# Second output stage of an attention and feed-forward layer: eight residual tiles loaded ahead into free weight space, transposed loads ahead of the first weight's last pieces

## What was changed

In the second output stage the residual tiles 6 to 13 leave the ring. They get buffers `px` of their own in the place of the projection weight `pw`, and their loads are issued as soon as the M stage has read that weight for the last time (`pe_m` at 32). The loads of ring tiles 0 to 5 move behind the transposed loads of z2. The w1 pieces 8 to 15 are issued after all eight transposed loads of the first chunk have landed, instead of after the matrix-vector products and the scores.

```diff
--- before.py
+++ after.py
@@ -64,7 +64,8 @@
               + [("T", 0, 8), ("O", 0, 0), ("O", 0, 1), ("T", 0, 9), ("O", 0, 2)]
               + [unit for i in range(6) for unit in (("O", 0, 3 + i), ("T", 0, 10 + i))]
               + [("O", 0, m) for m in range(9, 16)]
-              + [("T", 1, k) for k in range(16)] + [("O", 1, m) for m in range(16)])
+              + [("T", 1, k) for k in range(16)] + [("O", 1, m) for m in (0, 1, 2, 3, 4, 5, 14, 15)])
+EARLY_X = range(6, 14)
 UNIT = {unit: u for u, unit in enumerate(RING_UNITS)}
 
 
@@ -136,6 +137,7 @@
         ring = [sb(f"ring{i}", [128, 1024], F32, OFF_RING + 4096 * i) for i in range(6)]
         xin_off = [(OFF_ZT if i < 8 else OFF_P - 32768 if i < 12 else OFF_TM - 49152) + 4096 * i for i in range(16)]
         xin = [sb(f"xin{i}", [128, 1024], F32, xin_off[i]) for i in range(16)]
+        px = [sb(f"px{i}", [128, 1024], F32, OFF_P + 4096 * i) for i in range(8)]
         rbb = sb("rbb", [128, 1024], F32, OFF_RB)
         b2b = sb("b2b", [128, 1024], F32, OFF_RB)
         nwb = sb("nwb", [128, 1024], F32, OFF_NW)
@@ -226,6 +228,7 @@
         d_x1st = [E(nc.semaphore(f"d_x1st{i}")) for i in range(4)]
         d_z2st = [E(nc.semaphore(f"d_z2st{i}")) for i in range(2)]
         d_z2cm = [E(nc.semaphore(f"d_z2cm{i}")) for i in range(2)]
+        d_px = [E(nc.semaphore(f"d_px{i}")) for i in range(8)]
         d_xh = [E(nc.semaphore(f"d_xh{i}")) for i in range(NX)]
         d_out = [E(nc.semaphore(f"d_out{i}")) for i in range(NX)]
         d_xin = [E(nc.semaphore(f"d_xin{i}")) for i in range(16)]
@@ -309,10 +312,11 @@
                 s.dma_start(out=z2scr[128 * g:128 * (g + 1), :], in_=z2b[g % 2][:]).then_inc(d_z2st[g % 2], 16)
 
             def out_stores(b):
-                u = UNIT["T", 0, 8] + 6 if b == 0 else UNIT["O", 1, 6]
+                u = UNIT["T", 0, 8] + 6 if b == 0 else UNIT["O", 1, 14]
                 for m in range(16):
                     g = 16 * b + m
-                    last = min(UNIT["O", b, min(m + 1, 15)] + 6, UNIT["O", b, 15])
+                    last = UNIT["O", 0, min(m + 1, 15)] + 6 if b == 0 else UNIT["O", 1, 14] + m - 1
+                    last = min(last, UNIT["O", b, 15])
                     while u <= last:
                         load(u)
                         u += 1
@@ -335,7 +339,7 @@
             s.wait_ge(S["g_rb"], 16)
             s.wait_ge(S["v_x1"], 16)
             s.dma_start(out=rbb[:, 256:512], in_=pbg_h).then_inc(S["d_pb"], 16)
-            for u in range(UNIT["T", 1, 6], UNIT["O", 1, 6]):
+            for u in range(UNIT["T", 1, 6], UNIT["O", 1, 0]):
                 load(u)
             s.wait_ge(S["g_zt"], 24)
             s.wait_ge(d_z2st[0], 128)
@@ -343,6 +347,11 @@
             load_z2cm(0, range(4))
             s.wait_ge(S["pe_s"], 16)
             load_z2cm(0, range(4, 8))
+            for u in range(UNIT["O", 1, 0], UNIT["O", 1, 14]):
+                load(u)
+            s.wait_ge(S["pe_m"], 32)
+            for m in EARLY_X:
+                s.dma_start(out=px[m - 6][:], in_=x_tile(16 + m)).then_inc(d_px[m - 6], 16)
             out_stores(1)
             s.wait_ge(S["g_rb"], 32)
             s.dma_start(out=b2b[:], in_=b2b_h).then_inc(S["d_b2"], 16)
@@ -1175,8 +1184,13 @@
 
             def residual(b, m):
                 g = 16 * b + m
-                u = UNIT["O", b, m]
-                landed(a, u)
+                if b == 1 and m in EARLY_X:
+                    a.wait_ge(d_px[m - 6], 16)
+                    src = px[m - 6]
+                else:
+                    u = UNIT["O", b, m]
+                    landed(a, u)
+                    src = ring[u % 6]
                 if m == 0:
                     a.wait_ge(S["pe_n"], 16 * (b + 1))
                     a.wait_ge(S["v_a12"], b + 1)
@@ -1184,7 +1198,7 @@
                 if m >= 4:
                     a.wait_ge(d_x1st[g % 4], 64 * b + 16 * (m // 4))
                     a.wait_ge(S["a_z2"], g - 3)
-                a.activation(out=xo[g % 4][:], in_=ring[u % 6][:], func=AF.Identity, bias=A2[:, g:g + 1],
+                a.activation(out=xo[g % 4][:], in_=src[:], func=AF.Identity, bias=A2[:, g:g + 1],
                              scale=A1[:, g:g + 1]).then_inc(S["a_tl"], 1)
 
             def std2(g):
@@ -1420,11 +1434,10 @@
                 if k % 2 == 0:
                     load_w1(k // 2)
                 centre(1, k)
+            g_.wait_ge(d_z2cm[0], 128)
             g_.wait_ge(S["pe_mv"], 2)
-            for i in range(8, 12):
-                load_w1(i)
             g_.wait_ge(S["pe_s"], 16)
-            for i in range(12, 16):
+            for i in range(8, 16):
                 load_w1(i)
             g_.wait_ge(S["d_rbb"], 32)
             add_row(1, 0)
```

## The program it belongs to

```python
h   = layernorm(x)                       # x: (16, 2048, 1024) float32
qkv = (layernorm(h)*norm_w + norm_b) @ qkv_w.T + qkv_b
w   = softmax(einsum('ncq,nck->nqk', q, k * 2048**-0.5), axis=2)   # 1024 x 1024 per sequence
x1  = x + (einsum('nqk,nck->ncq', w, v) @ proj_w.T + proj_b + h)
z2  = layernorm(x1)
g   = fix8(pwlin_gelu(fix8(z2 @ w1 + b1)))   # w1: 1024 x 4096, rounded to multiples of 2**-8
out = x1 + fix8(g @ w2 + b2)                 # w2: 4096 x 1024
```

## The kernel as it stood

| what | value |
|---|---|
| median of 3 runs | 1332.67 us (1331.65 to 1335.35) |
| profiled execution, its own time | 1332.81 us |
| its span on the slowest core | 1330.1 us |
| spans of the eight cores | 1324.9 to 1330.1 us |
| PE busy | 1304.4 us (98%) |
| DVE busy | 1027.8 us (77%) |
| ACT busy | 815.1 us (61%) |
| POOL busy | 576.5 us (43%) |
| DMA | 149.14 MB, mean 112 GB/s |

### Its profile

How to read it: one execution, slowest core, us unless ns; L and a number is a source line. 1 busy time by engine, 2 the same in 40 slices (tenths; PEclk the granted TensorE clock), 3 DMA queues, 4 the chain that set the end, 5 groups by cost and what they waited for, 6 DMA issues and landing times.

```text
span 1330.1 us, 22031 instructions; the slowest of 8 cores (1324.9 to 1330.1 us)
## 1 busy us (share of the span) xinstructions
PE 1304.4 (98%) x6270; PEld 595.0 (45%) x6270; DVE 1027.8 (77%) x1685; ACT 815.1 (61%) x1303; POOL 576.5 (43%) x413
## 2 busy tenths in 40 slices
PE   6999999999999998999999999999999999999998
PEld 3444454444444443444444444444444444444443
DVE  7466755633257898988988898898898888889884
ACT  5326634615157887676666666667667676666760
POOL 5624676548057210444444443444434434443440
PEclk9999999999999999999999999999999999999999
DMA  9996589699988892200310220130031022002003
GB/s 280 172 226 168 167 217 280 227 239 235 168 225 313 162 177 67 72 24 17 89 55 17 57 72 17 37 107 17 17 91 54 17 57 72 19 30 80 16 17 111
DMA packets 85435, 149.14 MB, mean 112 GB/s; under 512 B 40724, under 2 KB 41020, under 8 KB 85316
## 3 DMA queue, kind: packets, MB, share of 16 engines
q1 hardware_dynamic: 78100, 121.51, 30.5%
q0 software_dynamic: 6912, 25.17, 11.7%
q10 hardware_dynamic: 304, 1.06, 0.5%
HBM read 122.52 MB, written 41.97 MB: 124 GB/s over the span
## 4 chain that ended last, share of the span: by engine, by line
PE 86%; DVE 5%; issue 3%; DMA 3%; ACT 1%; DVEq 0%; POOL 0%; ACTq 0%; SPq 0%; POOLq 0%
PE pf L667 30%; PE pf L697 17%; PE pf L680 15%; PE pf L556 5%; PE pf L384 4%; PE pf L420 4%; PE pf L446 3%; PE pf L498 3%; PE pf L540 2%; DVE gb L1019 1%; PE pf L519 1%; DMA z2scr<-z2b 1%; DVE rbits L1032 1%; DVE mx L839 1%; DMA rbb<-rbscr 1%
## 5 line engine op out<-in xcount | busy, mean ns | idle before, releaser
L1450 POOL TENSOR_TENSOR gb<-gb,ga 128x512 f32<-128x512 f32 x224 | 323.0, 1442 | 476.0 <-ACT gb L1222 476.0
L1032 DVE SCALAR_TENSOR_TENSOR rbits<-ga,gb 128x512 int32<-128x512 f32 x256 | 288.4, 1126 | 0.8
L1212 ACT ACTIVATE kb<-pf,b1x 128x512 int32<-128x512 f32 x256 | 174.9, 683 | 182.8 <-PE pf L667 182.0
L680 PE MATMUL pf<-w2a,yt 128*128 128x512 bf16 x1024 | 256.9, 379 | 7.3 <-ACT yt L1230 5.4
L697 PE MATMUL pf<-w2b,yt 128*128 128x512 bf16 x1024 | 252.5, 379 | 0.1
L667 PE MATMUL pf<-z2cmA,w 128*128 128x512 bf16 x1024 | 242.2, 381 | 0.0
L667 PE MATMUL pf<-z2cmB,w 128*128 128x512 bf16 x1024 | 241.9, 379 | 0.0
L1027 DVE SCALAR_TENSOR_TENSOR gb<-rbits,gb 128x512 f32<-128x512 int32 x256 | 225.1, 879 | 0.0
L1221 ACT ACTIVATE ga<-kb 128x512 f32<-128x512 int32 x256 | 159.8, 624 | 74.7 <-DVE rbits L1032 72.1
L1222 ACT ACTIVATE gb<-kb,c 128x512 f32<-128x512 int32 x256 | 181.4, 709 | 0.0
L1009 DVE TENSOR_SCALAR rbits<-kb 128x512 int32<-128x512 int32 x256 | 111.2, 434 | 82.8 <-ACT kb L1212 80.3
(11 more groups left out here) (108 smaller groups left out, 1090.9 us busy)
## 6 DMA issues: line engine op xcount, KB each, us to landing
ring<-xs SPq DMA_DIRECT2D x48, 512.0 KB, 5.9
ring<-xt_h SPq DMA_DIRECT2D x32, 512.0 KB, 12.8
x1scr<-xo SPq DMA_DIRECT2D x32, 512.0 KB, 5.0
xh<-x1scr SPq DMA_DIRECT2D x64, 256.0 KB, 2.7
ys<-xh SPq DMA_DIRECT2D x64, 256.0 KB, 2.0
z2scr<-z2b SPq DMA_DIRECT2D x32, 256.0 KB, 3.7
w<-w_h POOLq DMA_DIRECT2D x16, 512.0 KB, 12.9
xin<-xs SPq DMA_DIRECT2D x15, 512.0 KB, 13.4
```

Source lines behind the costliest of these rows:

```text
L680: mm = t.matmul(bank(tt), y_tile(c, ft, tt), w2[0][:, ft, :], start=(ft == 0), stop=(ft == 31))
L1032: v.scalar_tensor_tensor(out=rbits[n % 5][:], in0=ga[n % 3][:], scalar=256.0, in1=gb[n % 3][:], op0=ALU.mult, op1=ALU.add).then_inc(S["v_h ...
L1212: a.activation(out=kb[n % 3][:], in_=bank(h_bank(n)), func=AF.Identity, bias=b1x[:, n % 32:n % 32 + 1], scale=256.0).then_inc(S["a_k"], 1)
L1450: g_.tensor_tensor(out=gb[n % 3][:], in0=gb[n % 3][:], in1=ga[n % 3][:], op=ALU.subtract).then_inc(S["g_d"], 1)
```

## Forecast, written ahead of the run

TensorE was taken as busy through the second output stage except three stops, 2.33 us; the later two were to give 1.0 us and the first to stay: 1332.7 - 1.0 = 1331.7 us, within 1328.5 to 1337.5 us.

## On the chip

New time over old: 1.0179, so slower.

The changed kernel took 1362.07 us in the median of seven executions (1341.96 to 1409.3 us), the kernel before 1331.59 us beside it; the ratio is 1.0179, 95% interval 1.0143 to 1.0215. In a second comparison, on another chip, the same two kernels took 1341.2 and 1331.93 us, ratio 1.0068 (1.0051 to 1.0085). The two comparisons differ because in six of the seven executions of the first one two or more cores of a die showed a mean granted clock of about 0.975 or less (in the profiled one two cores, for some 150 us), which came in one execution of four in the second; without it the change costs 9 to 10 us, with it about 30 us.

The account below looks back on a forecast made before the run.

Parts of the forecast that it names:

- What bounds the kernel there: Second output stage: TensorE works from 373 to 431 us without a long break, and the feed-forward part follows without a gap.
- three short stops: TensorE in the second output stage waits 1.05, 0.80 and 0.48 us for VectorE to empty a PSUM pair, 2.33 us together.
- The gain: Second output stage: eight loads, 4.2 MB, leave the traffic, so slow stores land sooner and 1.0 us is won.
- the two later stops: TensorE's 0.80 and 0.48 us waits in the second output stage, behind slow stores; 1.28 us should shrink to about 0.3 us.
- as cancelling at the bias row, so the 1.05 us stay: Before the output stage: added dense traffic and sooner transposed loads balance, leaving TensorE's first stop at 1.05 us.
- The other side, as named: Bias row crowded by w1 pieces and eight tiles: TensorE stops 7.4 us longer at third tile, about 1340 us; slower 0.20.
- the two hops of the row: The bias row's store, 7.03 us, and broadcast, 7.82 us, together 14.85 us, which nothing hides; the first sum starts at 377.4 us.

## Review

### Why the prediction was wrong

The prediction was 1331.7 us, a gain of 1.0 us, with 0.20 for slower; measured were 1341 us where no cores ran at a lower clock for long, and 1362 us in the median of the first comparison. The main cause is the late bias row, which now travels beside the last w1 pieces and the eight tiles: its broadcast took 13.45 us instead of 7.82 on the core compared (core 0), TensorE stopped 7.05 us instead of 1.05 ahead of the third tile of the second output stage, and a stop of 6.12 us made by itself in the kernel before cost 7 us (1341.19 against 1334.15 us).

*What bounds the kernel there: right.* The prediction took TensorE as busy throughout the stage but for three short stops, with the feed-forward part right behind, so that a late first sum makes the kernel longer. On the core compared, the feed-forward part starts 7.94 us later. Its parts are 7.05 - 1.05 = 6.00 us of stop; about 2.2 us at half clock after it (17 matmuls from 388.15 to 394 us, 5.85 us, where at full clock, 64 in 13.81 us, they take 3.7); 0.88 us by which the first tile began later (374.03 against 373.15 us); less 1.28 us of later stops that went: 7.8 us. The span of this core grew by 8.7 us.

*The gain: quicker stores were right, what they are worth was not shown.* With eight loads out of the stage its stores were to land sooner and the two later stops, 0.80 and 0.48 us, to shrink by 1.0 us. On the same core the median time to landing in this stage fell from 5.1 to 2.9 us for an x1 store and from 3.7 to 2.1 us for a z2 store; with a stop made by itself and no transfer moved it stayed at 5.6 and 4.0 us. The two stops vanished, but on this core they vanished with that stop alone as well, so the run of the change does not show that the quicker stores removed them.

*The step that failed: the prediction took the new traffic ahead of the stage and the quicker transposed loads "as cancelling at the bias row, so the 1.05 us stay".* They did not cancel: the 1.05 us became 7.05. The transposed loads did get through sooner: the last was issued by 340 us instead of 370 us. But the last w1 pieces, which now wait for them, were issued from 344 to 360 us instead of from 326 to 342 us, and landed in the very stretch in which the row travels. Between 362 and 386 us GpSimd's queue moved 2.30 MB instead of 0.34 MB. A look at one stretch's DMA share of 0.95 before and 1.01 after says nothing of this; the split by queue does. With w1 held back until the row had landed, the broadcast took 3.8 to 5.2 us and nothing stopped ahead of the third tile; the eight tiles, issued where the change had put them, were through before the row set out. With the eight tiles held back instead, the broadcast took 5.1 to 10.8 us. With w1 and the ring loads reordered but without the eight tiles, it took 4.8 to 10.4 us and the time was 1335.92 us (ratio 1.0027). In the changed kernel it took 12.6 to 13.5 us on all cores. So neither part alone makes the loss: w1 lands beside the row and holds up the tiles (40.5 us to landing in the median on the core compared, 10.8 us with w1 held back), which then stand beside the row as well. Holding w1 back brought the row back in time but not the kernel (1352.77 us): TensorE then stopped five times later in the stage, 14.0 us in all on one core. That the late row is what costs rests on the stop made by itself and on the sum above.

*The other side, as named: nearly to the number.* The prediction said that if the two hops of the row became half as long again, TensorE would stop 7.4 us longer and the time be about 1340 us. The hops took 20.88 us instead of 14.85, all but 0.4 us of the growth in the broadcast, the stop grew by 6.0 us, and the time without the low-clock cores was 1341 us. That the time agrees so well is in part luck: the stop grew less than was said, and the half clock behind it, which was not in the sum, made up for that. What was wrong was its chance. One reason may lie in the rows that were read: they were of one core, on which the broadcast had been the slowest of all eight (7.82 us, the others 3.5 to 7.0), so it looked as if the row were already travelling in a crowd.

*What was not foreseen at all: the clock.* Nothing in the prediction allowed for it. The half clock behind the stop came on every core and cost about 2 us on the core compared. The 0.81 of two cores from about 399 to 557 us cost another 22 us where it came (spans of 1360.5 us against 1338.8 us on the longest of the others). It came after the stop in the profiled execution, but what brings it stays open: on the second chip the changed kernel took 1341.2 us with the same stop and had it at most in one execution of four, and the kernel before with a stop of 7.97 us and no moved transfers did not show it in its profile. One of thirteen executions of the unchanged kernel there took 1356.4 us with four cores at a mean clock of 0.975 to 0.977, so a low clock of this size is not the change's alone.

### What to carry to other kernels

A small transfer that gates the busiest engine, here a bias row over HBM, is the first thing to look at when loads are moved to an earlier place: list by queue what will be in flight when it is issued, and read its landing time on all cores, not on the slowest one. Moving bytes out of one stage only pays where the stage that receives them has room; here both holding back the eight tiles until the row had landed (stop moved to the seventh tile, 1344.75 us) and holding back w1 (five stops, 1352.77 us) passed the crowding on to the stores. A stop of some microseconds of TensorE costs more than itself, because the matmuls after it start at a lower granted clock: here 17 of them took 5.85 us instead of 3.7 behind a stop of 7.05 us.

### What the runs showed of the hardware

Transfers of different queues shared the DMA engines by turns. While the broadcast of 0.53 MB was under way in the changed kernel, the three busy queues moved 119, 121 and 121 packets in 7 us on core 0, and the broadcast took 13.45 us; beside w1's queue alone, in the kernel with w1 and the ring loads reordered, the two moved 95 and 96 packets in 3 us on core 2, and it took 10.4 us; with nothing beside it it took 3.8 us (core 0 with w1 held back). The Trainium skill, "DMA: Bandwidth & Descriptors", section "Queues, rings and completion order", says that an engine goes round the queues that have work, one whole packet at a time; the equal counts agree with that. The turns are not the whole delay: beside the full queues none of the row's packets moved for some 3 us after its issue, and with nothing beside it the first moved within 2 us. What holds them up at the start is not shown.

The granted clock fell from 1.00 to 0.50, the 1.2 GHz level, while TensorE stood still for 7.38 us on core 4, and was back at the 2.4 GHz level some 5 us after the restart; with the stop filled by matmuls it stayed at 1.00 on the same schedule. The 0.81 that followed on two cores in the profiled execution lies between those two levels. The Trainium skill, "TensorE: Matmul & The Clock Gate", section "Seeing it yourself", tells of a peak-current limit at 13/16 of the clock that takes a whole die. Here 0.81 stood on cores 4 and 5, while cores 6 and 7 of the same die were at 1.00 from 396 to 432 us and had a mean of 0.96 or more from 432 to 560 us. Whether it is that limit is not shown; if it is, the measurement decides, and it need not take the whole die.
